# Attention sums of the layered steps turned by VectorE 32x32 transposes instead of TensorE, with new orders and PSUM banks

## The diff under test

In both attentions, VectorE turns the weighed sums out of PSUM in blocks of 32x32 (`flip`, one for each half), inverts the denominators, divides in SBUF, and turns the rows back in blocks of 32x32 (`flip_back`) straight into the operand of the projection. The parts `o_out`, `att_out`, `co_out`, `catt_out` of ScalarE and `o_turn`, `att_turn`, `co_turn`, `catt_turn` of TensorE are gone. The buffers `att_s`, `att_c`, `attT` give way to `attT_s`, `attT_c`. The places of all parts of the layered steps, on all engines, and the PSUM banks of their products are new; those of the first block keep their values.

```diff
-        o_s = words(S)
-        att_s = words(S).rearrange("p (q c) -> p q c", q=QT)
+        FLIP = 2 * HW * HALVES + 32 - 2 * HW
+        def flipped():
+            return words(S // 32 * FLIP).rearrange("p (b r) -> p b r", r=FLIP)
+        o_s, attT_s = flipped(), words(S)
...
-                if name == "o_turn":
-                    b = BANKS["o_turn"][i]
-                    pe.wait_ge(o_sb, HALVES * m + i + 1)
-                    free(b)
-                    turn4(b, four(o_s)).then_inc(ob_ps, 1)
-                    owner[b] = (att, HALVES * m + i + 1)
-                if name == "att_turn":
-                    b = BANKS["att_turn"][0]
-                    pe.wait_ge(att, HALVES * (m + 1))
-                    free(b)
-                    turn4(b, att_s).then_inc(sa_ps, 1)
-                    owner[b] = (sa_T, m + 1)
                 if name == "so":
                     b = BANKS["so"][0]
-                    pe.wait_ge(sa_T, m + 1)
+                    pe.wait_ge(att, m + 1)
                     free(b)
-                    out_project(wcols(m, W_SO, D), b).then_inc(so_ps, 1)
+                    out_project(attT_s, wcols(m, W_SO, D), b).then_inc(so_ps, 1)
...
-            def divide(b, half, attended):
-
-                o = bank(b).rearrange("p (x r) -> p x r", r=32)[:, :, 0:2 * HW].rearrange("p x (s d) -> p x s d", d=HW)
-                handle.reciprocal(rd[:, half, :, :], o[:, :, :, HD1]).then_inc(own.next(), 1)
-                after_own()
-                n = 2 * HD1
-                dst = attended.rearrange("p q (j r) -> p (q j) r", j=GROUP)[:, :, half * n:(half + 1) * n]
-                return handle.tensor_tensor(dst.rearrange("p x (s d) -> p x s d", d=HD1), o[:, :, :, 0:HD1],
-                                            rd[:, half, :, :].unsqueeze(3).to_broadcast([P, QT * GROUP, 2, HD1]), ALU.mult)
+            def flip(b, half, o):
+
+                return handle.transpose(o[:, :, 2 * HW * half:2 * HW * half + 32], bank(b).rearrange("p (b q) -> p b q", q=32))
+
+            def of_heads(o):
+
+                return o[:, :, 0:2 * HW * HALVES].rearrange("p b (x d) -> p b x d", d=HW)
+
+            def invert(o, rd):
+
+                return handle.reciprocal(rd, of_heads(o)[:, :, :, HD1])
+
+            def divide(o, rd):
+
+                rows = of_heads(o)[:, :, :, 0:HD1]
+                return handle.tensor_tensor(rows, rows, rd.unsqueeze(3).to_broadcast([P, S // 32, 2 * HALVES, HD1]), ALU.mult)
+
+            def flip_back(o, attT):
+
+                return handle.transpose(attT.rearrange("p (b x d) -> p b x d", x=2 * HALVES, d=HD1), of_heads(o)[:, :, :, 0:HD1])
...
-                if name == "divide":
-                    dve.wait_ge(ob_ps, HALVES * m + i + 1)
-                    dve.wait_ge(sa_ps, m)
-                    dve.wait_ge(b_h, 5 * B)
-                    divide(BANKS["o_turn"][i], i, att_s).then_inc(att, 1)
+                if name == "o_flip":
+                    dve.wait_ge(pv_ps, 16 * m + 8 * i + 8)
+                    dve.wait_ge(b_w, B)
+                    dve.wait_ge(*((o_sb, HALVES * m + 1) if i else (att, m)))
+                    flip(BANKS["weigh"][i], i, o_s).then_inc(o_sb, 1)
+                if name == "o_invert":
+                    dve.wait_ge(o_sb, HALVES * (m + 1))
+                    invert(o_s, rd_s).then_inc(own.next(), 1)
+                if name == "o_divide":
+                    after_own()
+                    divide(o_s, rd_s).then_inc(own.next(), 1)
+                if name == "o_back":
+                    after_own()
+                    dve.wait_ge(so_ps, m)
+                    flip_back(o_s, attT_s).then_inc(att, 1)
...
-                if name == "o_out":
-                    act.wait_ge(pv_ps, 16 * m + 8 * i + 8)
-                    act.wait_ge(ob_ps, HALVES * m + i)
-                    act.wait_ge(b_w, B)
-                    handle.activation(o_s, bank(BANKS["weigh"][i]), ACT.Copy).then_inc(o_sb, 1)
-                if name == "att_out":
-                    act.wait_ge(sa_ps, m + 1)
-                    act.wait_ge(n_ve, B)
-                    act.wait_ge(co_ps, m - 1)
-                    handle.activation(attT, bank(one("att_turn")), ACT.Copy).then_inc(sa_T, 1)
```

More of the change, by code:

```diff
@@ new lines, in build @@
+                128, 133, 146, 148, 153, 154, 165, 172, 176, 177],
+                        "scores": [5, 11, 12, 13, 31, 32, 33, 38, 43, 45, 57, 61, 65, 66, 75, 76, 87, 89, 93, 95, 107, 113, 116,
+                117, 126, 127, 132, 135, 147, 149, 164, 166],
+                        "out": [188, 190, 191, 192],
+                        "project_c": [-8, 21, 30, 52, 82, 104, 122, 138],
+                        "project_k": [-11, 25, 36, 51, 84, 103, 123, 137],
+                        "project_q": [-9, 26, 34, 39, 81, 83, 96, 136],
+                        "project_v": [-29, -28, -27, -13, -12, -10, -7, -6, -5, 35],
+                        "b_turn": 224,
+                        "b_up": [226, 227, 235, 236],
+                        "b_turn2": [279, 280],
+                        "b_down": 283,
+                        "z_turn": -37,
+                        "zc_turn": -26,
@@ new lines, in build @@
+                140, 141, 147, 158, 161, 164, 165, 173, 181, 182, 183],
+                        "v_out": [-6, 7, 9, 12, 48],
+                        "weighed": [68, 87, 109, 122, 144, 167, 189, 191],
+                        "c_out": [10, 37, 42, 69, 97, 118, 137, 155],
+                        "q_out": [11, 39, 46, 54, 98, 100, 113, 154],
+                        "k_out": [13, 38, 51, 66, 99, 119, 138, 152],
+                        "ctx_turned": [53, 55, 62, 63, 94, 95, 120, 121, 124, 125, 148, 149, 178, 179, 184, 185],
+                        "b_scale": 217,
+                        "b_turned": 230,
+                        "b_relu": [232, 233, 240, 241],
+                        "b_square": 249,
+                        "b_scale2": 261,
+                        "b_turned2": [285, 286],
@@ new lines, in build @@
+                -82, -79, -77, -72, -64, -62, -59, -57, -48, -46, -42, -38, -34, -22, -20, -18],
+                        "b_square": 10,
+                        "b_quant": 18,
+                        "b_affine": 39,
+                        "b_square2": 41,
+                        "b_max": 55,
+                        "b_levels": 58,
+                        "b_round": 60,
+                        "b_clip": 61,
+                        "b_out": 71,
+                        "lat_kv": -182,
+                        "x_norm": 212,
+                        "lat_stats": -311,
+                        "v_out": [-175, -171, -159, -156, -155],
+                        "ctx_kv": -172,
+                        "ctx_norm": -292,
+                        "lat_norm": -291,
+                        "lat_stats2": -289,
+                        "ctx_stats": -419,
+                        "lat_norm2": -268,
+                        "x_stats": 127,
+                        "x_out": -3,
+                        "b_stats": -2,
@@ new lines, in build @@
+                570, 575],
+                        "weigh": [527, 536, 544, 560, 577, 582, 602, 612, 622, 627, 636, 643, 653, 679, 689, 693],
+                        "cross_weigh": [931, 936, 969, 974],
+                        "shift_turn": [487, 597],
+                        "ck": 598,
+                        "c_turn": 790,
+                        "cq": 798,
+                        "co": 997,
+                        "f_turn": 1034,
+                        "f1": [1042, 1045, 1046, 1049],
+                        "cross_max": [857, 863, 865, 871, 875, 876, 881, 883],
+                        "f2": 1055,
+                        "cv": 492,
+                        "s_turn": 314,
+                        "cshift_turn": 891,
+                        "qk": [322, 327],
+                        "so": 758,
+                        "v": 381,
@@ new lines, in build @@
+                267, 268, 269, 270, 271, 272, 273, 274, 275, 276, 277, 278, 279, 281, 282, 283, 285, 286, 287, 289, 290, 292,
+                293],
+                        "f_mod": 458,
+                        "gelu": 462,
+                        "shift_out": [199, 252],
+                        "cv_out": 202,
+                        "s_mod": 117,
+                        "cshift_out": 387,
+                        "cross_exp": [393, 394, 395, 399, 401, 402, 403, 407, 408, 411, 413, 416, 419, 420, 424, 425],
+                        "v_out": 156,
+                        "c_mod": 343,
@@ new lines, in build @@
+                -21, -20, -19, -15, -14, -13, -12, -10, -9, -7, -5, -4, -3, -2, -1, 0, 1, 3, 4, 6, 7, 9, 11],
+                        "co_flip": [194, 211],
+                        "o_back": 101,
+                        "x_so": 104,
+                        "c_stats": 106,
+                        "co_invert": 214,
+                        "ck_rope": [23, 24],
+                        "co_divide": 218,
```

(149 more changed lines are left out.)

1215 lines of the change are left out of this document (539 added, 676 removed), and 8 rows, old and new, of the table PLACED_POOL.

## The program it belongs to

```python
def _attn(q, k, v, mask):
    scores = jnp.einsum('bqhd,bkhd->bhqk', q, k) / np.float32(np.sqrt(HD))
    scores = jnp.where(mask[:, None, None, :], jnp.float32(-jnp.inf), scores)
    w = jax.nn.softmax(scores, axis=-1)
    return jnp.einsum('bhqk,bkhd->bqhd', w, v)
...
for i in range(NL):                                  # NL = 6, D = 128, H = 16, HD = 8
    xn = _adaln(x, noise_emb, n1_w[i], n1_b[i])
    qkv = xn @ qkv_w[i].T
    q, k, v = jnp.split(qkv, 3, axis=-1)
    ...
    a = _attn(q, k, v, src_mask).reshape(B, L, D) @ so_w[i].T
    x = x + a
    xn = _adaln(x, noise_emb, n2_w[i], n2_b[i])
    ...                                              # q of x, k and v of the 77 context rows
    a = _attn(q, k, v, ctx_mask).reshape(B, L, D) @ co_w[i].T
    x = x + a
    xn = _adaln(x, noise_emb, n3_w[i], n3_b[i])
    h = jax.nn.gelu(xn @ f1_w[i].T + f1_b[i], approximate=False)
    x = x + (h @ f2_w[i].T + f2_b[i])
```

## Baseline

| what | before |
|---|---|
| median of three runs | 2361.25 us (2357.6 to 2362.25) |
| profiled execution, span | 2365.3 us |
| PE busy | 2218.9 us (94%) |
| DVE busy | 1930.4 us (82%) |
| ACT busy | 1761.9 us (74%) |
| POOL busy | 1082.6 us (46%) |
| mean granted TensorE clock | 0.975 |

### Profiler output for the unedited kernel

The page is one execution under the profiler, slowest core; times in us unless marked ns, Lnnn a source line. Parts: engine busy times, 40 slices in busy tenths (PEclk is TensorE's granted clock), DMA queues, the critical chain, the costliest instruction groups (busy, mean ns, idle before and its releaser), DMA issues.

```text
span 2365.3 us, 46233 instructions
## 1 busy us (share of the span) xinstructions
PE 2218.9 (94%) x17034; PEld 960.1 (41%) x17034; DVE 1930.4 (82%) x3983; ACT 1761.9 (74%) x3601; POOL 1082.6 (46%) x1348
## 2 busy tenths in 40 slices
PE   6999999999688999999999999999999999999979
PEld 3455455545322333333343333333343334333336
DVE  6778889698778888888888888898888888888435
ACT  4778778696166778788888787887888887777744
POOL 3656556466334434434444443533454444432324
PEclk9999999999589999999999999999999999999979
DMA  2000000000312211212222321212222322111000
GB/s 84 2 1 1 1 2 1 30 1 20 90 50 63 82 50 54 65 46 72 62 67 69 82 63 48 67 51 66 54 74 63 81 63 66 49 49 52 25 23 19
DMA packets 108570, 113.07 MB, mean 48 GB/s; under 512 B 15809, under 2 KB 96951, under 8 KB 107319
## 3 DMA queue, kind: packets, MB, share of 16 engines
q1 hardware_dynamic: 108345, 110.12, 17.1%
HBM read 14.80 MB, written 1.05 MB: 7 GB/s over the span
## 4 chain that ended last, share of the span: by engine, by line
PE 63%; DVE 14%; ACT 10%; DMA 4%; POOL 4%; issue 3%; SPq 2%; DVEq 0%; POOLq 0%; ACTq 0%
PE psum L1487 11%; PE psum L1455 6%; PE psum L1467 6%; DVE A L1977 5%; PE psum L1258 4%; PE psum L1599 4%; PE psum L1591 4%; PE psum L1559 3%; PE psum L1388 3%; PE psum L1342 3%; DMA A<-A 3%; ACT A L2137 3%; DVE A L1999 3%; PE psum L1548 2%; PE psum L1354 2%
## 5 line engine op out<-in xcount | busy, mean ns | idle before, releaser
L1977 DVE TENSOR_REDUCE A<-psum 128x1 f32<-128x512 f32 x1536 | 969.9, 682 | 141.5 <-PE psum L1467 133.4
L2197 ACT ACTIVATE A<-psum 128x512 f32<-128x512 f32 x1536 | 821.4, 604 | 206.0 <-PE psum L1455 177.9
L1467 PE MATMUL psum<-A 64*128 64x512 bf16 x1536 | 421.8, 391 | 35.9 <-DVE A L1977 12.8
L1455 PE MATMUL psum<-A 64*128 64x512 bf16 x1536 | 403.9, 384 | 15.6 <-DVE A L1977 6.0
L1487 PE MATMUL psum<-A 128*9 128x512 f32 (+1 forms) x3072 | 405.2, 604 | 1.6 <-ACT A L2197 1.5
L2342 POOL TENSOR_TENSOR A<-A,rden 128x512 f32<-128x512 f32 x256 | 266.7, 1067 | 177.5 <-DVE rden L1862 176.7
L2373 POOL TENSOR_TENSOR A<-A 128x512 f32<-128x512 f32 (+1 forms) x78 | 96.6, 1239 | 301.8 <-DMA A<-A 291.8
L1467 PEld LDWEIGHTS psum<-A 64*128 64x128 bf16 x1536 | 105.1, 94 | 309.7 <-DVE A L1977 116.7
L2227 ACT ACTIVATE A<-psum 77x512 f32<-77x512 f32 x384 | 199.7, 598 | 30.3 <-PE psum L1548 29.7
L1455 PEld LDWEIGHTS psum<-A 64*128 64x128 bf16 x1536 | 103.5, 94 | 277.2 <-DVE A L1977 103.8
L2137 ACT ACTIVATE A<-psum,nm 128x512 f32<-128x512 f32 x256 | 176.0, 688 | 45.0 <-DVE nm L1850 44.1
(11 more groups left out here) (209 smaller groups left out, 3743.4 us busy)
## 6 DMA issues: line engine op xcount, KB each, us to landing
A<-A SPq DMA_DIRECT2D x456, 128.0 KB, 2.4
A<-A SPq DMA_DIRECT2D x336, 64.0 KB, 2.0
A<-zero SPq DMA_DIRECT2D x51, 128.0 KB, 2.4
wl<-in_wl SPq DMA_DIRECT2D x6, 1024.0 KB, 5.8
A<-A SPq DMA_DIRECT2D x36, 78.0 KB, 2.1
A<-in_nT SPq DMA_DIRECT2D x1, 1664.0 KB, 6.8
A<-in_w SPq DMA_DIRECT2D x2, 512.0 KB, 7.0
A<-in_w SPq DMA_DIRECT2D x1, 1024.0 KB, 6.1
```

Of the source, the lines that this page charges most:

```text
L1455: handle.matmul(bank(b), k_st[bt][lo:lo + ROW, h // 2, k * P:(k + 1) * P], q_st[m % 3][lo:lo + ROW, h // 2, :], start=True, stop=True).the ...
L1467: handle.matmul(bank(b), q_st[m % 3][lo:lo + ROW, pair, q * P:(q + 1) * P], k_st[bt][lo:lo + ROW, pair, :], start=True, stop=True).then_in ...
L1977: handle.tensor_reduce(nm[:, pair // 4, q, j, pair % 4:pair % 4 + 1], bank(BANKS["maximum"][i]), AX.X, ALU.max, negate=True).then_inc(mx, 1)
L2197: handle.activation(pT[:, block % 2, i % GROUP, :], bank(BANKS["scores"][i]), ACT.Exp, scale=HD1 ** -0.5).then_inc(ex, 1)
```

## Measured

The kernel now needs 1.5% less time.

The changed kernel takes 2328.06 us (median of 4 runs, 2323.18 to 2330.72) against 2361.75 us for the kernel before on the same chips: a ratio of 0.9848, with a 95% interval of 0.9827 to 0.9869. That is 34 us less; 2306 us had been forecast, in a range from 2265 to 2350.

A forecast was written before the change was run, and what follows sets the result against it. PE was taken to bound the layered steps, with DVE level after the change. A step falling 2.9 us gives 70 us over 24 steps; some 15 given back leaves about 55, so 2306 us, between 2265 and 2350.

The forecast's parts named there:

- PE bounds the steps, and gets 24 transposes fewer: Middle layered steps: PE, busy 64.3 of 66.4 us, sets the step until DVE takes its place; 24 transposes leave it.
- So PE falls by 3.8 us a step, to 60.5: PE in each layered step: 24 transposes of 128x128 fewer at 0.16 us each, 3.8 us less busy time.
- The price of a transpose: PE's transposes of 128x128: one was put at 76.9/492 = 0.16 us of PE.
- A step falls by 2.9 us, 70 us over 24 steps: Layered steps: with 3 us of slack the new step takes about 63.5 us, 2.9 less; 70 us over 24 steps.
- DVE gains 2.8 us a step and stands level with PE: VectorE in each layered step: 3.1 us lost, flips 3.8 and divisions with reciprocals 2.1 gained, so 60.4 us busy.
- Two full engines need some 3 us of slack in a step: Layered steps: PE and DVE, both full, can't interleave without waits; PE's slack goes from 2.1 to 3 us.
- Filling and draining, and new waits, give back 15 us: Filling and draining of the steps, and products for the maxima waiting on busier DVE, take back some 15 of 70 us.
- The strongest way to the other side, a flip of twice the reduction's time,: VectorE's six flips a step add 3.8 us, step 67.2, about 2380 us; slower by over 0.2% had chance 0.11.

## Review

### Why the prediction was right on the whole, and which step failed

The main cause of the measured gain: TensorE, busy for 96% of the middle steps, was rid of 24 transposes of 128x128 in each, and all orders were laid out for the work that was left. Neither half does it. With as many transposes put back as idle work in the changed kernel, it took a ratio of 1.0053 of the time before, where the change alone took 0.9848, so the whole gain and 13 us more were gone; TensorE's busy time rose by 2.33 us a step and the step by 2.31. With three quarters of the transposes cut from the kernel before, in its old orders, only 13.6 us came out (0.9936), though there TensorE's busy time fell by 1.0 us a step and not by 1.8 as in the change. With the transposes on VectorE but the old orders and banks, it took 1.0553, as TensorE was idle for 7.6 us a step. What new orders alone would give the old flow wasn't tried.

TensorE in the kernel before, a run of eight transposes and the products behind it (start, us, line, form, count):

```profile
1336.76 1.09 PE L1258 MATMUL psum<-ident,A 128*128 128x128 f32 x8
1337.78 0.39 PE L1455 MATMUL psum<-A 64*128 64x512 bf16 x2
```

- **PE bounds the steps, and gets 24 transposes fewer.** Right: PE is busy for 96.4% of the middle after the change as it was before, and put-back transposes lengthen the step by what they add to PE's busy time.
- **So PE falls by 3.8 us a step, to 60.5.** This is the step that failed. Over the same twelve steps PE's busy time fell by 1.8 us a step, from 63.84 to 62.05, and over the whole kernel by 44.8 us, 1.9 a step. Two terms were wrong, and the order counts for more than was allowed:
  - The price of a transpose: 0.16 us was the time that the group covers, divided by its count, and the end of each run of transposes overlaps the product behind it (in the lines above eight cover 1.09 us, but the next product starts after 1.02). Counted from each start to the next, the 24 transposes took 3.1 us a step, 0.13 each.
  - The other products were taken to cost what they had cost. Counted in the same way, the 64-row products of 512 columns hold PE for 0.8 us more a step, and the products of more rows with 512 columns for 0.5. Two 64-row products run at once when they stand side by side in PE's order and both can start; such pairs (two starts within 0.06 us) fell from 60.2 to 58.6 a step. After a pair the next 64-row product starts 0.23 us behind, so 1.6 pairs broken up are some 0.4 us by an estimate; what makes the rest wasn't tried. VectorE's load is one thing that costs pairs: without inversion and division, in the same order, there were 60.0 and PE was busy for 0.67 us less.
  - Twenty-four transposes a step cost 2.3 us by four or eight in a row, and 7.2 us singly between score products. The Trainium skill, "TensorEngine Tiling (Array Packing)", Key Properties, says that a change of the tiling mode drains TensorE and that different tiles run products in parallel. The trace agrees: pairs of 64-row products share their time, after a pair a product of more rows starts 0.32 us behind and a 64-row one 0.23 (medians of the changed kernel), and 38 more switches a step went with 4.8 us more than the same transposes cost without them.
- **A step falls by 2.9 us, 70 us over 24 steps.** It fell by 1.95 us, 47 over 24, so that 34 us came out where 55 had been forecast. The new step itself, 63.5 us forecast and 63.82 measured, came out close by luck: PE's busy time was put 1.55 us too low and its idle time 1.24 us too high, and the step before was read from a single one of 66.4 us where twelve have a mean of 65.77. That reading alone is 0.6 us of the 0.95 by which the fall was too large.
- **DVE gains 2.8 us a step and stands level with PE.** Right in sum for DVE: 1996.2 - 1930.4 = 65.8 us, 2.7 a step; PE stayed 2 us a step above it. By parts it was too low. A flip took 0.71 us for 0.63, an inversion 0.54 for 0.35, and a division 0.98 on average for 0.69, as one of the two in a step mostly met work of GpSimd, which makes 4.2 us net by durations. All of VectorE's durations add up to 86.9 us more and it was busy for 65.8 us more, so its operations overlap more. VectorE sets little: without inversion and division, 3.2 us a step less for it, the kernel fell by 0.7 us a step, and that through more pairs on PE and not through less waiting.
- **Two full engines need some 3 us of slack in a step.** Too high: PE's idle time didn't grow with the fuller VectorE, it was 1.76 us a step after and 1.93 before.
- **Filling and draining, and new waits, give back 15 us.** Right in sum: the last step's first maximum starts 51.1 us earlier, and the span is 36.4 us shorter. Of the 14.7 us between, 8.9 are the drain (190.3 to 199.2 us, mean granted clock 0.89 to 0.85) and 5.8 the end (40.9 to 46.7 us). The end took 46.7 us in every kernel with the new orders and 40.9 in every one with the old, so it comes with the orders and isn't a part of the drain that had been forecast.
- **The strongest way to the other side, a flip of twice the reduction's time,** didn't come about: 0.71 us against 0.68 for a reduction.

That ScalarE lost six copies a step wasn't tried alone. The changed kernel with the transposes put back by four has ScalarE's relief and the new orders, and is slower than the kernel before (1.0053), so these two alone don't make the gain.

### What to carry to other kernels

In a kernel whose engines all run at 80 to 96% in a fixed interleaving, work that is cut in place can turn into waiting (here half of what TensorE was spared), and moving it in place can cost several times the gain: here it cost 133 us over the kernel before, where the change gained 34. Price a product on TensorE from its start to the next one's start and by what stands beside it, not by its group's busy time: products of 64 rows share the array in pairs, and full-height work belongs in runs, not singly between them (0.25 us each for 0.11). Before a new order is judged, look at what it gives back in the drain.

### What the runs showed of the hardware that was not expected

An operation of VectorE with two SBUF inputs stood still while GpSimd worked. The division took 0.68 us in one attention of a step and mostly 1.5 us in the other. Both engines in order of time, POOL first:

```profile
1302.03 1.16 POOL L2465 TENSOR_TENSOR A<-A 128x512 f32<-128x512 f32 x1
1303.25 0.95 POOL L2467 CAST A<-A 128x512 bf16<-128x512 f32 x1
```

```profile
1302.20 1.54 DVE L2035 TENSOR_TENSOR A<-A 128x512 f32<-128x512 f32 x1
...
1322.18 0.68 DVE L2035 TENSOR_TENSOR A<-A 128x512 f32<-128x512 f32 x1
```

The first division starts at 1302.20 us, while GpSimd's operation runs to 1303.19, and ends 0.55 us behind that; the one at 1322.18 meets no work of GpSimd and takes 0.68 us. It goes both ways: GpSimd's conversion of L2467 starts while the division still runs, and takes 0.95 us in the 16 places where that is so, and 0.61 us in 54 of the 56 other places of its size. The Trainium skill, "SBUF — State Buffer", section SBUF: two separate sides, calls the port pair that VectorE and GpSimd share an exclusive lock: of a VectorE operation with two SBUF inputs and a GpSimd operation that reads SBUF, the one that starts first holds it and the other waits. The trace agrees. The division before the change read PSUM and a small SBUF tensor and took 0.42 us for 256 elements.

The reciprocal costs VectorE far more per element than other operations: from SBUF 0.17 us for 2 of a partition and 0.54 us for 64, which makes 6 ns for each further one, where a reduction of 512 takes 0.68 us in all. From PSUM it took 0.35 us for 32, and a minimum of the same 32 took 0.18. And a 32x32 transpose of 128x512 f32 costs the same from PSUM (0.706 us) as from SBUF (0.699 us), hardly more than the reduction.
